# Graph network layer: edge attributes and node numbers from PSUM instead of SBUF, as operands of the one-hots and selectors

**Trace summary.** The page is one execution under the profiler, slowest core; times in us unless marked ns, Lnnn a source line. Parts: engine busy times, 40 slices in busy tenths (PEclk is TensorE's granted clock), DMA queues, the critical chain, the costliest instruction groups (busy, mean ns, idle before and its releaser), DMA issues.

```text
span 1064.8 us, 37284 instructions
## 1 busy us (share of the span) xinstructions
PE 915.9 (86%) x10546; PEld 606.1 (57%) x10546; DVE 772.8 (73%) x2330; ACT 421.9 (40%) x1209; POOL 782.2 (73%) x826
## 2 busy tenths in 40 slices
PE   7898889889888898889888888898888888898886
PEld 6465555555555565556555555565556555565554
DVE  7677777777777777777777777777777777777764
ACT  6334343434343434343434334343434343434342
POOL 5777777777777777777777777777777777777770
PEclk9899999999999999989999999999999999999996
DMA  8334343434343434343434343434444443434340
GB/s 264 92 98 114 98 113 98 113 98 116 98 114 98 113 99 114 100 112 99 112 101 113 100 115 98 113 103 114 104 107 110 103 111 102 110 101 112 102 112 21
DMA packets 128644, 114.81 MB, mean 108 GB/s; under 512 B 60626, under 2 KB 107164, under 8 KB 128636
## 3 DMA queue, kind: packets, MB, share of 16 engines
q0 software_dynamic: 38688, 66.08, 23.6%
q1 hardware_dynamic: 61212, 32.35, 11.8%
q10 hardware_dynamic: 28736, 16.28, 5.3%
HBM read 107.71 MB, written 6.92 MB: 108 GB/s over the span
## 4 chain that ended last, share of the span: by engine, by line
POOL 40%; issue 38%; DMA 9%; DVE 5%; POOLq 4%; PE 2%; DVEq 1%; ACT 1%; SPq 0%; ACTq 0%
POOL arena L445 40%; DMA arena<-h_table,index 6%; DVE arena L727 3%; POOLq L308 2%; DMA index<-src_dram 1%; DVE arena L718 1%; POOLq L453 1%; POOLq L441 1%; DMA acc_k<-xb_dram 1%; PE bank L954 0%; PE bank L956 0%; DMA edges<-edges_dram 0%; POOLq L433 0%; DMA h_table<-arena 0%; PE bank L967 0%
## 5 line engine op out<-in xcount | busy, mean ns | idle before, releaser
L445 POOL DMA_INDIRECT arena<-h_table,index x806 | 769.4, 955 | 255.5 <-issue 235.8
L1006 PE MATMUL bank<-arena,selector 128*32 128x192 f32 (+2 forms) x6448 | 362.9, 332 | 80.0 <-DVE arena L727 79.9
L727 DVE TENSOR_TENSOR arena<-bank,arena 128x288 f32<-128x288 f32 x806 | 332.4, 448 | 0.0
L1006 PEld LDWEIGHTS bank<-arena,selector 128*32 128x32 f32 x6448 | 235.9, 110 | 142.4 <-DVE arena L727 107.5
L718 DVE TENSOR_TENSOR arena<-bank,arena 128x256 f32<-128x256 f32 x461 | 179.6, 390 | 172.9 <-DMA arena<-h_table,index 163.7
L980 PE MATMUL bank<-weights,hidden 64*128 64x224 f32 x1620 | 227.4, 392 | 0.0
L980 PEld LDWEIGHTS bank<-weights,hidden 64*128 64x128 f32 x1620 | 143.3, 194 | 117.2 <-issue 112.9
L967 PE MATMUL bank<-edges,weights 128*128 128x512 f32 x236 | 131.6, 642 | 33.6 <-DMA edges<-edges_dram 31.6
L500 ACT ACTIVATE hidden<-bank 128x512 f32<-128x512 f32 x118 | 64.2, 544 | 228.5 <-PE bank L967 104.3
L757 DVE TENSOR_TENSOR selector<-arena,attr 128x1024 f32<-128x1024 f32 x116 | 126.7, 1092 | 25.2 <-PE bank L1006 9.7
L1042 PE MATMUL bank<-weights,acc_t 128*128 128x96 f32 (+3 forms) x696 | 103.1, 299 | 0.0
(11 more groups left out here) (105 smaller groups left out, 490.2 us busy)
## 6 DMA issues: line engine op xcount, KB each, us to landing
edges<-edges_dram SPq DMA_DIRECT2D x59, 256.0 KB, 2.7
arena<-h_table,index POOLq DMA_INDIRECT x806, 2.5
edges<-edges_dram SPq DMA_DIRECT2D x59, 192.0 KB
rows_in<-rows_dram ACTq DMA_DIRECT2D x58, 80.5 KB
out_dram<-normed ACTq DMA_DIRECT2D x58, 80.0 KB
xa_t<-xa_dram ACTq DMA_DIRECT2D x58, 64.0 KB
index<-src_dram SPq DMA_DIRECT2D x177, 2.0 KB
attr<-attr_dram SPq DMA_DIRECT2D x60, 28.0 KB
```

The lines of the kernel that those rows point to most:

```text
L445: pool.indirect_dma_start(out=gathered[:, j, :], out_offset=None, in_=table, in_offset=bass.IndirectOffsetOnAxis(ap=index[g // 2][:, col:c ...
L727: last = nc.vector.tensor_tensor(bass.AP(arena, products_at + (2 * g + k) * PROD, [[ARENA, P], [KIND_STEP, 3], [V_CH, 3], [1, V_CH]]), kin ...
L1006: last = nc.tensor.matmul(sums_ps[ab][c * WINDOW:(c + 1) * WINDOW, to:to + count * length], selector[:, j * P + c * WINDOW:j * P + (c + 1) ...
```

**Old kernel.**

| | us |
|---|---|
| median of 3 runs | 1071.25 (1067.49 to 1073.93) |
| the profiled execution | 1066.65 |
| its span in the profile | 1064.8 |
| PE (TensorE) busy | 915.9 (86%) |
| POOL (GpSimd) busy | 782.2 (73%) |
| DVE (VectorE) busy | 772.8 (73%) |
| ACT (ScalarE) busy | 421.9 (40%) |
| chain that ended last: POOL 40%, issue 38%, DMA 9%, DVE 5% | |

**Computes.**

```python
hid = silu(edge_scalars @ fc_w1 * _inv(R))          # 103125 x 64
w = hid @ fc_w2 * _inv(FC_HID)                      # 103125 x 224, split into w1..w5
es, ev = h_s[edge_src], h_v[edge_src]               # gathered rows of 160 floats
e0, e1 = edge_attr[:, :1], edge_attr[:, 1:4]        # 4 attributes per edge
m_s1 = w1 * es * e0
m_s2 = w4 * einsum('eci,ei->ec', ev, e1) * _inv(3)
m_v1 = (w2 * es)[:, :, None] * e1[:, None, :]
m_v2 = w3[:, :, None] * ev * e0[:, :, None]
m_v3 = w5[:, :, None] * cross(ev, e1[:, None, :]) * _inv(2)
agg = segment_sum(mid, edge_dst, n) * inv_nn        # then linear maps, gates
out = layernorm(x + gated)
```

**Modification.** The buffer of attributes holds one pair's, and is loaded anew in every iteration. TensorE multiplies the identity with the attributes of a half of the tiles, which puts a copy of them into PSUM, in banks 0 and 2 behind the weights (two more matmuls per iteration). The numbers 0 to 31 are copied once into the last 32 columns of the same banks. `point` and `select` read these copies. One-hots and selectors of the second half are made together, ahead of `multiply(it, 2)`, where the one-hots stood ahead of `multiply(it, 1)` and the selectors behind `multiply(it, 2)`.

```diff
-    attr = sb("attr", [P, (pairs + 2) * PAIR_ATTR])
+    attr = sb("attr", [P, PAIR_ATTR])
...
+    BEHIND = 2 * W_COLS
+    attr_ps = [banks[i][:, BEHIND:BEHIND + n * COMP] for i, n in ((0, HALF), (2, SLOTS - HALF))]
+    iota_ps = [banks[i][:, 512 - WINDOW:512] for i in (0, 2)]
...
# SyncE: ahead of the loops
-            sp.wait_ge(s_attr, 16)
-            sp.dma_start(attr[:, PAIR_ATTR:2 * PAIR_ATTR], attr_d[:, PAIR_ATTR:2 * PAIR_ATTR]).then_inc(s_attr, 16)
# SyncE: first in an iteration
+                        sp.wait_ge(s_w, it * NG + (4 - NG))
+                        sp.dma_start(attr[:, :], attr_d[:, bass.ds(following * PAIR_ATTR, PAIR_ATTR)]).then_inc(s_attr, 16)
# SyncE: once per pair
-                    c = bass.ds((v + 2) * PAIR_ATTR, PAIR_ATTR)
-                    sp.wait_ge(s_attr, v * 16 + 32)
-                    sp.dma_start(attr[:, c], attr_d[:, c]).then_inc(s_attr, 16)
...
# VectorE, once, ahead of the first memset of acc_c
+            dve.wait_ge(s_const, 2)
+            for io in iota_ps:
+                nc.vector.tensor_copy(io, iota[:, :]).then_inc(s_iota_ps, 1)
# VectorE, point
-                io = iota[:, :].rearrange("p (j n) -> p j n", j=1).to_broadcast([P, n, WINDOW])
+                io = iota_ps[half].rearrange("p (j n) -> p j n", j=1).to_broadcast([P, n, WINDOW])
                 dve.wait_ge(s_rel, it + 1)
+                dve.wait_ge(s_w, it * NG + 2 * (half + 1))
                 nc.vector.tensor_tensor(hot, io, r, ALU.is_equal).then_inc(s_onehot, 1)
# VectorE, select
-                dve.wait_ge(s_attr, v * 16 + 16)
                 dve.wait_ge(s_agg, it * NG + 4 * (half + 1))
-                e = attr[:, bass.ds((v * SLOTS + a) * COMP, n * COMP)].rearrange("p (j k n) -> p j k n", k=COMP, n=1)\
-                    .to_broadcast([P, n, COMP, WINDOW])
+                e = attr_ps[half].rearrange("p (j k n) -> p j k n", k=COMP, n=1).to_broadcast([P, n, COMP, WINDOW])
# VectorE, iteration
                     point(it, v, 0)
                     select(it, v, 0)
                     multiply(it, 0, last_pair)
-                    point(it, v, 1)
                     multiply(it, 1, last_pair)
                     add_sums(it, 0, at_node(0))
-                    multiply(it, 2, last_pair)
+                    point(it, v, 1)
                     move_window(v, 0, j)
                     select(it, v, 1)
+                    multiply(it, 2, last_pair)
                     multiply(it, 3, last_pair)
# TensorE, once, ahead of the first use of the banks
+            pe.wait_ge(s_iota_ps, 2)
# TensorE, mlp_pair, ahead of its matmuls
+                if q < 2:
+                    pe.wait_ge(s_attr, it * 16 + 16)
+                    a = q * HALF * COMP
+                    n = attr_ps[q].shape[1]
+                    nc.tensor.matmul(attr_ps[q], ident[:, :], attr[:, a:a + n], start=True, stop=True)
```

More of the change, by code:

```diff
@@ L231, in build @@
     sums_ps = banks[4:6]
+    BEHIND = 2 * W_COLS
+    attr_ps = [banks[i][:, BEHIND:BEHIND + n * COMP] for i, n in ((0, HALF), (2, SLOTS - HALF))]
+    iota_ps = [banks[i][:, 512 - WINDOW:512] for i in (0, 2)]
+    assert BEHIND + HALF * COMP <= 512 - WINDOW
     turned_ps = banks[6]
@@ L282, in build @@
     s_zeroed = sem("accumulators_zeroed")
+    s_iota_ps = sem("window_numbers_in_psum")
     s_sums_zero = sem("unit_sums_zeroed")
@@ L396, in _ @@
                 sp.wait_ge(s_out, loaded)
-                sp.wait_ge(s_attr, (pairs + 2) * 16)
+                sp.wait_ge(s_attr, loaded)
             sp.wait_ge(s_final_norm, 1)
@@ L1037, in _ @@
             hidden_half(0, 1, True)
+            pe.wait_ge(s_const, 1)
             mlp_pair(0, 0)
```

**Effect.** Run time went up by 7.8%.

| | before | after |
|---|---|---|
| median, us | 1069.95 (1067.49 to 1073.93, 4 runs) | 1155.65 (1149.04 to 1166.67, 4 runs) |
| ratio, 95% interval | | 1.078 (1.068 to 1.088) |
| profiled execution, us | 1066.65, span 1064.8 | 1166.67, span 1164.6 |
| granted TensorE clock, mean | 0.969 | 0.876 |

The profiled execution after, from which all waits and turns of the changed kernel are read, is the longest of the four, over 1.5% above the fastest, and the ratio leaves it out. The others took 1149.04 to 1162.23 us, with a granted clock of 0.879, 0.894 and 0.897. The first fence is the page of the changed kernel: busy times, the granted clock in 40 slices, the chain that ended last (by engine, then by line), and two groups (busy us, mean ns | idle before them, us).

What follows compares the result with a forecast made beforehand. GpSimd's indirect gathers were taken to bound the nested loops. From 1071.25 us, 5 us came off for fewer stretched gathers and 0.3 us was added for the prologue, giving 1066.5 us, range 1061 to 1073 us.

Steps and rivals of the forecast that it cites:

- GpSimd bounds the loops before, by its row of gathers: Nested loops: GpSimd issues 806 indirect gathers back to back, 955 ns mean, about 17.6 us per iteration of 14.
- Gathers are stretched where VectorE reads two operands from SBUF: Gathers in the loops: shared SBUF access lengthens them by 6.9 us; one operand in PSUM removes about 5 us.
- The selectors get no shorter: VectorE's selector builds: reading PSUM at the same element count, so no shorter instructions expected.
- What the change does to VectorE and TensorE is off the path: Loops: two small matmuls with weight loads per iteration take well under 1 us of slack; VectorE waits for gathers anyway.
- The way to the other side: Loops: later shared waits hold products, GpSimd waits for a slot, 0.15 us in 58 iterations, 1080 us; called unlikely.
- The prologue's 0.3 us: Prologue: two copies ahead of VectorE's memsets, which feed the span computation, give back some 0.3 us.

**Why the prediction was wrong.**

The prediction was 1066.5 us, about 0.4% faster; the kernel became 7.8% slower. The main cause is TensorE's clock, which fell behind waits for edges that the new order of SyncE's queue made: with nothing changed but these waits filled by matmuls that nobody reads, the kernel took 0.987 of the time before instead of 1.078. Point by point:

**GpSimd bounds the loops before, by its row of gathers.** Right for the kernel before: 806 gathers from 24.0 to 1037.7 us, 17.6 us per iteration of 14. In the changed kernel it no longer does: GpSimd's idle time is 357.5 us instead of 255.5. In all seven variants that were run it stayed at 256 to 260 us.

**Gathers are stretched where VectorE reads two operands from SBUF, and the change takes about 5 of 6.9 us of that away.** The mechanism was right and the size a little low: the gathers' sum fell from 769.4 to 762.8 us, the mean from 955 to 946 ns. With the node numbers alone put back in SBUF, 2.7 us came back in the gathers and 2.9 us in the time. With the new order of VectorE's work but both operands in SBUF, a gather that started 0.50 us before a selector build's end took 1.32 us instead of 0.95, the gathers grew by 21.7 us, and the kernel was 2% slower than before. So what the operands in PSUM are worth depends on the order they are put in: 6.6 us against the old order, some 29 us (791.1 against 762.4) against the new one. The Trainium skill, page "SBUF — State Buffer", section "Who interferes with whom", says that a VectorE instruction with two SBUF inputs contends with a GpSimd instruction that reads SBUF; the traces agree.

**The selectors get no shorter.** Right: 1092 to 1088 ns in the mean.

**What the change does to VectorE and TensorE is off the path: two small matmuls per iteration, under 1 us of slack, are absorbed.** This step failed: it counted only the work that the change adds to the two engines, and had no term for SyncE's queue and none for TensorE's clock. The two matmuls were absorbed as such: with SyncE's attribute wait and load moved behind the edge loads, and all the rest of the change kept, the kernel took 1055.57 us, 0.990 of before. What closed the loop is SyncE's queue. The change puts a wait on TensorE's second pair of weight matmuls, and a load, ahead of the loads of the next edges, on which TensorE itself waits. That closes a ring: edges land, TensorE's program runs up to the second pair, the wait is over, attribute load issued, edge loads issued, edges land. TensorE came to wait 116.7 us for edges, where it had waited 31.6.

**The main cause is the clock that falls behind those waits.** With the changed kernel's queue left as it is and two matmuls that nobody reads (1.56 us) put into TensorE's wait for the edges, the kernel took 1058.05 us, 0.987 of before, with a granted clock of 0.993 instead of 0.876 to 0.897, and its mean turn, from one edge matmul to the next, was 17.54 us instead of 19.39. So the ring itself, at the full clock, is not longer than GpSimd's pace (17.5 us with the operands in PSUM): the only two turns of the changed kernel at the full clock throughout took 17.30 us, from the edge matmul at 420.68 us to that at 437.98, and 17.18. After a wait of 1.7 to 2.6 us the granted clock was mostly 0.50 (1.2 GHz): the edge matmul took 2.07 us instead of 1.12 and the weight matmuls behind it 1.86 instead of 1.03. In one turn (515.35 to 535.89 us) the matmuls up to the clock's return were longer by about 2.9 us in sum, and the turn took 20.54 us; 20.54 - 2.9 is about 17.6. The edge matmul was slow in 39 of 59 cases; in 16 more turns the clock fell only in the matmuls behind it, so that 55 of 57 turns took 18.6 us or more. The excess passes to the end because the second pair then ends later and with it the next edge loads. The Trainium skill, page "TensorE: Matmul & The Clock Gate", section "HAM oscillation — how this bites in real kernels", describes this for a matmul kernel whose waits for a DMA are about 3 to 5 us: the clock falls in each, and each next tile starts slow. The trace agrees in kind, and here waits of about 2 us (116.7 us in 58) were enough.

**Why the wait or the load alone is little.** The wait alone, added to the kernel before, cost nothing (ratio 1.001): without the rest, it was over when SyncE came to it. With the wait ahead and the load behind, the ring is closed too, and TensorE waited 85.6 us, but a full-clock turn was 16.7 us and 10 of 59 edge matmuls were slow; the time was 0.993 of before. 21 of its 57 turns took 18 us or more, but the mean was 17.63: slow turns were made up in turns shorter than GpSimd's 17.5. With the load ahead too, the full-clock turn is some 0.6 us longer (17.3 us) and the waits are longer (116.7 us in all), which leaves next to no room. That this is why the load matters is worked out from these turns; no run isolates it.

**The way to the other side** was named as 1080 us, by products held past their reuse so that GpSimd waits for a slot. GpSimd did come to wait for VectorE's products, 94.0 us, but as a consequence: VectorE waited 145.3 us for TensorE. The attributes' transfer was suspected of arriving late itself; it was what stood behind it in the queue that did.

**The prologue's 0.3 us** can't be told: the first gather started at 24.0 us before, at 25.1 after, and at 24.8 in the kernel before with only SyncE's wait added.

Open: of the 10.5 us that the kernel with the attribute wait and load behind the edge loads gains, GpSimd's row explains about 6.3 (762.4 + 256.2 against 769.4 + 255.5); the profiled tails after the start of the last gather (22.6 against 27.1 us) may hold the rest, but the kernel before with the wait added had a tail of 22.4 us at a time like that of before. It wasn't tried further. Nor was the load ahead of the edges isolated with operands in PSUM and without the two matmuls: the kernel before, with SyncE's wait and a load that nobody reads put ahead of its edge loads, took 1.029 of its time (1100.03 us), but its gathers, with both operands in SBUF, were 23 us longer. And it stays open what decides whether the clock falls behind a given wait.

**What to carry to other kernels.**

When a change puts a wait or a transfer into a queue, read what stands behind it in that queue and whether the engine waited for is itself waiting for that: a ring has a length, and it must be compared with the pace of the bound engine, with room for a turn at the lower clock. An engine at 86% busy isn't off the path if a pause of 2 us halves its clock; filling the pause with matmuls that nobody reads is a cheap test, and here a cure. Where VectorE and GpSimd overlap, one operand in PSUM makes the order of VectorE's work harmless; with both in SBUF the same reordering cost 2%.

**What the runs showed of the hardware that was not expected.**

- Waits of 1.7 to 2.6 us, once in 17 to 21 us, were enough to bring the granted clock to 0.50 behind nearly all of them, in 39 of 59 edge matmuls at once and in 16 turns in the matmuls behind, though TensorE was 88% busy over the span. With shorter mean pauses (85.6 us in 57, 1.5 us each) the edge matmul right behind was slow in 10 of 59 cases, and in the kernel before, with 0.6 us each, in 13: the length of that one wait does not decide it alone.
- Adding 1.56 us of TensorE work per iteration made the changed kernel 8.4% faster (0.987 against 1.078 of before), with TensorE 95% busy.
- A gather that starts while VectorE runs an instruction with two SBUF operands is held to near that instruction's end: 0.50 us ahead of the end cost it 0.37 us, 0.21 us ahead cost 0.08 us; with one operand in PSUM it cost nothing. Who starts first matters: in the kernel before with SyncE's wait and an unread load added, 37 gathers that started within 0.04 us of a selector build's start kept 0.94 to 0.95 us, and the 42 that started 0.05 us or more behind it, and over 0.3 us before its end, took 1.21 to 1.98 us.
